# Decoder block: attention weights by quads, GpSimd division in cross-attention, W1 in chunks, lighter phase boundaries

### What is the reference?

```python
# self-attention, 16 heads of 32, relative positions on both sides
q, k, v = heads(x @ Wq + bq), heads(x @ Wk + bk), heads(x @ Wv + bv)
scores = (q k^T + q . pos_emb[l - r] + k . pos_emb[l - r]) / sqrt(32)
a = layernorm(softmax(scores) v @ Wo + bo + x) * gamma + beta
x = layernorm(x + a)
# cross-attention, 16 heads of 64, causal mask
q, k, v = x Wq + bq, ctx Wk + bk, ctx Wv + bv
w = softmax(where(causal, q k^T / sqrt(64), -inf))
x = layernorm(x + concat(w v) @ Wo + bo)
# 16 slots gather from the tokens, one expert per slot, tokens read the slots
o = slots + mha(slots, x, x; d_W*)
h = layernorm(o) * g + b                      # one row per expert e
o = o + (silu(h W1[e] + b1) * silu(h Wg[e] + bg)) W2[e] + b2
x = layernorm(x + mha(x, o, o; c_W*))
# W1, Wg: (16, 512, 2048); W2: (16, 2048, 512)
```

### What does the change do?

- Self-attention's three weights are stored on the host as (partition, quad, k x 128). The first quad's part of Wq is loaded ahead of x, that of Wk behind x, that of Wv behind the tables; the other three quads' parts follow behind the first cross-attention weights, and the second quad's projections wait for them.
- Other 512 x 512 weights are stored on the host so that each partition's row is one contiguous run.
- Cross-attention: GpSimd multiplies each tile of exponentials by its inverse sum before TensorE turns it. The inverses are taken in two halves. The spread, the transposes of the inverses, the copy of the raw context and its scaling are gone; ScalarE takes the context out of PSUM with its bias in one pass.
- Experts: W1 of expert 2 is loaded in four chunks, each as soon as expert 0 has used the same chunk; the first wide product no longer waits for the small setup of the phase, only the first narrow one does.
- Slots: one of VectorE's adds moves behind the first part of the norm, and the filler matmuls around it change in number.
- Every block is made without GpSimd's drain at its end, and the barrier between phases uses semaphores only.

```diff
-        wq, wk, wv, oc = (kept(keep, i) for i in range(4))
+        wq, wk, wv = (kept(keep, i).rearrange("p j (k n) -> p j k n", n=P) for i in range(3))
+        rows_wo, oc = kept(keep, 0), kept(keep, 3)
...
-        block = ctx.enter_context(nc.Block())
+        block = ctx.enter_context(nc.Block(no_gpsimd_drain=True))
...
+            def weights(n, w, first_quad):
+                part = slice(0, 1) if first_quad else slice(1, QUADS)
+                sp.dma_start(w[:, part, :, :].rearrange("p j k n -> p j (k n)"), dr["a_w" + n][:, part, :])\
+                    .then_inc(sem[f"a_w{n}_{'in' if first_quad else 'rest'}"], 16)
+
+            weights("q", wq, True)
             for k in range(K4):
                 sp.dma_start(xT[:, k, :], dr["xT"][:, k, :]).then_inc(sem[f"a_x_in{k}"], 16)
-                sp.dma_start(wq[:, k, :], dr["a_wq"][:, k, :]).then_inc(sem["a_wq_in"], 16)
...
+            weights("k", wk, True)
             sp.dma_start(emask[:, :, :], dr["emask"]).then_inc(sem["a_tables_in"], 16)
...
-            sp.dma_start(wk[:, :, :], dr["a_wk"]).then_inc(sem["a_wk_in"], 16)
-            sp.dma_start(wv[:, :, :], dr["a_wv"]).then_inc(sem["a_wv_in"], 16)
+            weights("v", wv, True)
...
+                if c == 0:
+                    for n, w in (("q", wq), ("k", wk), ("v", wv)):
+                        weights(n, w, False)
...
-            pe.wait_ge(sem["a_wq_in"], 16 * K4)
+            pe.wait_ge(sem["a_wq_in"], 16)
...
             def turn(n, i):
-                pe.wait_ge(sem["b_exped"], NP * n + i + 1)
+                pe.wait_ge(sem["b_normed"], NP * n + i + 1)
...
-            def inverses(n):
-                pe.wait_ge(sem["b_cx_raw"], n + 1)
-                pe.wait_ge(sem["b_invb"], n + 1)
-                for t in range(T4):
-                    mm = pe.transpose(ps_c[:, t * P:(t + 1) * P], invb[:, t, :, :].rearrange("p h d -> p (h d)"), ident)
-                mm.then_inc(sem["b_inv_ready"], 1)
...
-            def cx_raw(n):
+            def cx_out(n):
                 act.wait_ge(sem["b_cx_ready"], n + 1)
-                act.activation(cx2[:, n, :], ps_c[:, :], ACT.Copy).then_inc(sem["b_cx_raw"], 1)
...
+                act.activation(cx2[:, n, :], ps_c[:, :], ACT.Identity, bias=cols[:, n, 1:2]).then_inc(sem["b_cx_out"], 1)
...
-            def cx_scale(n):
-                dve.wait_ge(sem["b_inv_ready"], n + 1)
-                dve.tensor_tensor(cx2[:, n, :], ps_c[:, :], cx2[:, n, :], ALU.mult).then_inc(sem["b_cx_scaled"], 1)
+            def invert(n, half):
+                ticks = slice(4 * half, 4 * half + 4)
+                dve.wait_ge(sem["b_exped"], NP * n + 4 * half + 4)
+                dve.reciprocal(inv[n % 2][:, ticks], sm[n % 2][:, ticks]).then_inc(sem["b_inverse"], 1)
...
+        @block.gpsimd
+        def _(pool):
+            def norm(n, i):
+                if i % 4 == 0:
+                    pool.wait_ge(sem["b_inverse"], 2 * n + i // 4 + 1)
+                    pool.sem_inc(sem["b_pool_waited"], 1)
+                tile = sc[n % 2][i][:, 0:width(i)]
+                pool.tensor_scalar(tile, tile, inv[n % 2][:, i:i + 1], None, ALU.mult).then_inc(sem["b_normed"], 1)
+
+            for n in range(PAIRS):
+                for i in range(NP):
+                    norm(n, i)
...
-                fill(3 + 5 * n, 128)
+                fill(6 + 2 * n, 128)
...
-                if e >= 2:
+                if e == 2:
+                    for k in range(K4):
+                        sp.wait_ge(sem["d_first_chunk" if k < K4 - 1 else "d_wide"], k + 1 if k < K4 - 1 else 1)
+                        settle()
+                        sp.dma_start(w1[j][:, k, :], dr["w1"](e)[:, k, :]).then_inc(sem[f"d_w1_in{j}"], 16)
+                elif e > 2:
                     sp.wait_ge(sem["d_wide"], 2 * e - 3)
...
+                if e == 0:
+                    pe.wait_ge(sem["d_set"], 3)
...
-            pe.wait_ge(sem["d_set"], 3)
...
-        nc.all_engine_barrier()
+        nc.all_engine_barrier(sem_only=True)
```

More of the change, by code:

```diff
@@ L271, in project_qk @@
                     pe.wait_ge(sem["a_wk_in"], 16)
-                mm = pe.matmul(projected(g, which), (wq, wk)[which][:, k, j * P:(j + 1) * P], xT[:, k, :],
+                if k == 0 and g == 1:
+                    pe.wait_ge(sem[("a_wq_rest", "a_wk_rest")[which]], 16)
+                mm = pe.matmul(projected(g, which), (wq, wk)[which][:, j, k, :], xT[:, k, :],
                                start=(k == 0), stop=(k == K4 - 1))
@@ L280, in project_v @@
                     pe.wait_ge(sem["a_wv_in"], 16)
+                if g == 1 and t == 0:
+                    pe.wait_ge(sem["a_wv_rest"], 16)
                 if t == 0:
@@ L634, in _ @@
             steps(quad)
-A_SEMS = ["a_" + n for n in ["dve_waited", "pool_waited", "act_waited", "sp_waited", "wq_in", "wk_in", "wv_in", "cols_in", "tables_in",
+A_SEMS = ["a_" + n for n in ["dve_waited", "pool_waited", "act_waited", "sp_waited", "wq_in", "wk_in", "wv_in", "wq_rest", "wk_rest", "wv_rest", "cols_in", "tables_in",
                              "ident_in", "hi_stacked", "lo_stacked", "q_staged", "k_staged", "cx_out",
@@ L1121, in _ @@
                     if i == 2 and inside(n - 3):
-                        cx_raw(n - 3)
-                    if i == 4 and inside(n - 4):
-                        cx_out(n - 4)
+                        cx_out(n - 3)
                 if inside(n + 1):
@@ L1171, in _ @@
             dve.wait_ge(sem["b_const_in"], 48)
-            for n in range(PAIRS + 3):
+            for n in range(PAIRS + 1):
                 for half in (0, 4):
@@ L1176, in _ @@
                             add_max(n, i)
-                    if half == 0 and inside(n - 3):
-                        spread(n - 3)
                     if half == 0 and inside(n - 1):
-                        invert(n - 1)
+                        invert(n - 1, 1)
+                    if half == 4 and inside(n):
+                        invert(n, 0)
                     for i in range(half, half + 4):
@@ L1183, in _ @@
                             pt_out(n - 1, i)
-                        if i == 5 and inside(n - 3):
-                            cx_scale(n - 3)
+        @block.gpsimd
[9 more added lines that the diff above has]
+                    norm(n, i)
 Q_OF_PAIR = {2: [0, 1], 4: [2], 6: [3]}
-B_SEMS = ["b_" + n for n in ["dve_waited", "sp_waited", "q_out", "cx_raw", "cx_scaled", "cx_out", "score", "summed",
-                             "exped", "inverse", "invb", "inv_ready", "turned", "pt_out", "cx_ready"]]
+B_SEMS = ["b_" + n for n in ["dve_waited", "sp_waited", "pool_waited", "q_out", "cx_out", "score", "summed",
+                             "exped", "inverse", "normed", "turned", "pt_out", "cx_ready"]]
 SB = NS
@@ L1466, in _ @@
             link(dve.scalar_tensor_tensor(ho, o, ns[:, 6:7], rows["gamma"][:, :], ALU.subtract, ALU.mult))
+            dve.tensor_tensor(ob, ps_s[0:SB, 1, :], rows["b2"][:, :], ALU.add).then_inc(sem["f_ob"], 1)
             dve.wait_ge(sem["f_o_std"], 1)
@@ L1644, in wide @@
                 w = (w1, wg)[i][j]
-                pe.wait_ge(sem[f"d_w{'1g'[i]}_in{j}"], 16 * (e // 2 + 1 + j * MORE_PIECES[i]))
+                more = j * MORE_PIECES[i] + (K4 - 1) * (i == 0 and j == 0 and e >= 2)
+                pe.wait_ge(sem[f"d_w{'1g'[i]}_in{j}"], 16 * (e // 2 + 1 + more))
                 if e:
@@ L1651, in wide @@
                                        w[:, k, f * 512:(f + 1) * 512], start=(k == 0), stop=(k == K4 - 1))
+                    if (e, i) == (0, 0) and k < K4 - 1:
+                        mm.then_inc(sem["d_first_chunk"], 1)
                 mm.then_inc(sem["d_wide"], 1)
@@ L1989, in _ @@
                     .then_inc(sem["e_probs"], 1)
-D_SEMS = (["d_" + n for n in ["set", "part", "added", "sp_waited", "wide", "narrow", "pre", "pre_g",
+D_SEMS = (["d_" + n for n in ["set", "first_chunk", "part", "added", "sp_waited", "wide", "narrow", "pre", "pre_g",
                               "in", "turned", "prod", "exp", "one", "inv", "silu"]] + [f"d_w2_last{c}" for c in range(FQ)]
@@ L2015, in views @@
                             "d_cols", "c_cols")}
-    dr.update({"a_w" + n: chunks(t["a_w" + n]) for n in "qkv"})
+    dr.update({"a_w" + n: t["a_w" + n] for n in "qkv"})
     dr.update({
-        "xT": chunks(t["xT"][0]), "a_oc": chunks(t["ctxT"][0]), "b_wkv": lambda i: t["b_wkv"][i],
+        "xT": chunks(t["xT"][0]), "a_oc": rows_of(t["ctxT"]), "b_wkv": lambda i: t["b_wkv"][i],
         "a_band_q": scratch("band_q", (2, HQ, P, T4, WIN)), "a_band_k": scratch("band_k", (2, HQ, P, T4, WIN)),
         "b_k": lambda n: k2[n], "b_v": lambda n: v2[n], "b_wq": lambda n: t["b_wq"][n],
-        "na_wo": chunks(t["attn_Wo"]), "na_bo": bc(t["attn_bo"]), "gamma": bc(t["attn_ln_gamma"]), "beta": bc(t["attn_ln_beta"]),
-        "x": tile(t["x"]), "nb_wo": chunks(t["xattn_Wo"]), "nb_bo": bc(t["xattn_bo"]), "out": tile(out),
```

(23 more changed lines are left out.)

43 lines of the change are left out of this document (11 added, 32 removed).

### Where does the old version spend its time?

One profiled execution on the slowest core, in us unless ns is written; L12 is line 12 of the kernel. 1 busy time (PEld: TensorE's weight loads), 2 busy tenths in 40 slices (PEclk: granted clock), 3 DMA queues, 4 the chain that ended last, 5 costly groups with the idle time before them and its releaser, 6 DMA issues. The chain is left out here.

```text
span 1104.6 us, 12061 instructions; the slowest of 8 cores (1095.0 to 1104.6 us)
## 1 busy us (share of the span) xinstructions
PE 787.7 (71%) x4490; PEld 418.1 (38%) x4490; DVE 316.8 (29%) x847; ACT 247.2 (22%) x536; POOL 155.8 (14%) x137
## 2 busy tenths in 40 slices
PE   4888998988678799889885555545654555455787
PEld 2575776766447355436331111111111111111334
DVE  3424575645536476423210000000000000000015
ACT  1445556555212555213000000000000000000003
POOL 0015464654523000010000000000000000000101
PEclk9988999988795899999997677876777767676999
DMA  9599999999829711239899999999999999999991
GB/s 262 155 297 302 310 310 306 308 282 318 269 68 321 253 49 31 93 99 313 300 335 341 339 340 344 342 339 342 342 347 343 341 340 348 340 349 344 308 330 57
DMA packets 65545, 308.19 MB, mean 279 GB/s; under 512 B 6912, under 2 KB 7296, under 8 KB 58704
## 3 DMA queue, kind: packets, MB, share of 16 engines
q1 hardware_dynamic: 47472, 270.72, 74.0%
q10 hardware_dynamic: 18016, 36.70, 11.2%
HBM read 266.51 MB, written 40.89 MB: 278 GB/s over the span
## 5 line engine op out<-in xcount | busy, mean ns | idle before, releaser
L619 POOL TENSOR_SCALAR a_sc<-a_sc,a_inv 128x512 f32<-128x512 f32 x64 | 101.7, 1590 | 100.7 <-DVE a_inv L542 94.8
L1801 DVE COPY ctx<-d_ps_u 128x512 f32<-128x512 f32 x16 | 11.1, 692 | 341.1 <-PE d_ps_u L1650 341.1
L1979 POOL TENSOR_TENSOR tok<-tok,first_wg 128x512 f32<-128x512 f32 x4 | 4.9, 1266 | 538.2 <-DMA first_wg<-in_c_bo 538.2
L1916 ACT ACTIVATE ctx<-d_ps_u 128x512 f32<-128x512 f32 x16 | 9.6, 597 | 308.9 <-PE d_ps_u L1650 308.9
L1650 PE MATMUL d_ps_u<-next_wg,first_hT 128*32 128x512 f32 x256 | 42.9, 833 | 41.7 <-DMA next_wg<-in_e_Wg 41.7
L1680 PE MATMUL d_ps_p<-first_w,ctx 128*32 128x512 f32 x256 | 43.0, 833 | 36.1 <-DMA first_w<-in_e_W 34.5
L1650 PE MATMUL d_ps_u<-first_wg,first_hT 128*32 128x512 f32 x256 | 41.5, 807 | 38.1 <-DMA first_wg<-in_e_Wg 38.1
L1680 PE MATMUL d_ps_p<-keep,ctx 128*32 128x512 f32 x256 | 43.3, 830 | 33.6 <-DMA keep<-in_e_W 32.0
L1650 PE MATMUL d_ps_u<-first_w,first_hT 128*32 128x512 f32 x256 | 43.8, 847 | 30.6 <-DMA first_w<-in_e_W 28.6
L389 ACT ACTIVATE a_stage_q<-rows_sums 128x640 f32<-128x640 f32 x64 | 45.1, 705 | 87.7 <-PE rows_sums L252 54.2
L552 DVE COPY a_pt<-a_ps_t 128x512 f32<-128x512 f32 x64 | 44.1, 689 | 65.7 <-PE a_ps_t L233 64.9
(11 more groups left out here) (243 smaller groups left out, 1325.0 us busy)
## 6 DMA issues: line engine op xcount, KB each, us to landing
first_w<-in_e_W SPq DMA_DIRECT2D x16, 4096.0 KB, 67.5
first_wg<-in_e_Wg SPq DMA_DIRECT2D x8, 4096.0 KB, 67.3
next_w<-in_e_W SPq DMA_DIRECT2D x7, 4096.0 KB, 67.4
next_wg<-in_e_Wg SPq DMA_DIRECT2D x7, 4096.0 KB, 67.5
keep<-in_e_W SPq DMA_DIRECT2D x6, 4096.0 KB, 67.6
band_q<-a_stage_q SPq DMA_DIRECT2D x64, 272.0 KB, 7.0
band_k<-a_stage_k SPq DMA_DIRECT2D x64, 272.0 KB, 10.1
a_rk<-band_k ACTq DMA_DIRECT2D x16, 1024.0 KB, 10.9
```

Of the source, the lines that this page charges most:

```text
L619: pool.tensor_scalar(sc[i % SC][:, :], sc[i % SC][:, :], inv[:, i:i + 1], None, ALU.mult).then_inc(sem["a_normed"], 1)
L1801: dve.tensor_copy(pre[:, 1, :], ps_u[:, 1, :]).then_inc(sem["d_pre_g"], 1)
```

### What were the times without the change?

| | |
|---|---|
| median of 3 runs | 1098.15 us (1095.9 to 1101.74) |
| profiled execution | 1106.43 us, span of its slowest core 1104.6 us |
| spans of the 8 cores | 1095.0 to 1104.6 us |
| PE / PEld busy | 787.7 us (71%) / 418.1 us (38%) |
| DVE / ACT / POOL busy | 316.8 us (29%) / 247.2 us (22%) / 155.8 us (14%) |
| DMA | 308.19 MB, mean 279 GB/s |
| where the chain that ended last lies | from 539 us to the end nearly all in the experts' phase and its tail |

### What was predicted before the run?

It took TensorE as the limit in cross-attention and DMA in the experts; 2.5 + 5.1 + 2.5 + 3 + 2 = 15 us saved, less 1 us charged for GpSimd, gave 1084 us, with 1072 to 1097 holding it 8 times in 10.

### What happened to the run time?

The kernel now needs 1.2% less time.

The kernel after took 1086.68 us (median of 6 runs, 1084.12 to 1096.89) against 1100.69 us before (median of 6 runs). The ratio is 0.988 with an interval of 0.9843 to 0.9918, so it is about 13 us faster. The prediction was 1084 us, with a range of 1072 to 1097.

A forecast was written before the change was run, and what follows sets the result against it.

The forecast's parts named there:

- five terms and one charge: Whole kernel: savings of 2.5, 5.1, 2.5, 3 and 2 us, sum 15, against 1 us for turns waiting on GpSimd.
- the main term: Cross-attention, limited by TensorE: 32 transposes fewer save 5.1 us of its busy time, and the stage's end about 2.5.
- 2.5 us of tail: End of cross-attention: one transpose group and two passes of 684 and 711 ns leave the last chain, about 2.5 us.
- 1 us for waits on GpSimd: Cross-attention: GpSimd's division, about 8 us a pair against 9 to 10 available, barely fits; 1 us charged in all.
- Contiguous weights: Weights stored as contiguous rows: said to lie off the path, with no saving counted.
- the case in which narrow tiles cost as much as wide ones: Cross-attention: GpSimd needs 12.8 us a pair, the stage grows 3 us, about 1112 us in all; slower had chance 0.07.
- Three boundaries at 1 us each: Three phase boundaries ahead of the experts' stream, each costing about 2.5 us: without drains 1 us off each, 3 in all.
- The start: First 12 us, TensorE idle: 0.75 MB less ahead of the first projections saves 2 to 4 us, taken as 2.5.
- The experts' stream: Window at 540 us, 264 GB/s against 341: a hole of 2.3 us that chunks of W1 mostly close, taken as 2.
- savings ahead of the stream shift the end: Stages ahead of the experts' steady weight stream: what is saved there should shift the kernel's end one for one.

### Why was the prediction right, and where a step of it missed?

The forecast was 1084 us, faster, as the sum of five terms and one charge. The kernel took 1086.68 us, 13 us less than before. The direction, the range and the main term held; one term was not there, one that was put at nothing gave 1 to 3 us, one was undersized, and one thing that the change could have cost was not seen.

**The main cause is cross-attention.** GpSimd's division takes the 32 transposes of the inverses from TensorE, and the spread, the scaling and a second ScalarE pass from the others. From its first scores to the next phase, cross-attention went from 124.4 to 114.8 us in the traces. Put into the kernel before alone, with 16 cheap matmuls that compute nothing behind it to move a fetch of instructions out of a tight loop, this part gave a ratio of 0.9899 on a chip where the whole change gave 0.9887: 11.3 us (6.6 to 15.9) of 12.6. The forecast had 5.1 us of TensorE's busy time and 2.5 us of tail, less 1 us for waits on GpSimd: 6.6 together. A pause at the scores of the third pair, which has another cause, is a part of the 9.6 us. Without it the stage went from 120.5 to 113.0 us, and to 113.7 and 114.2 in two executions of the part alone: 6.3 to 7.5 us less. So mechanism and size of this term held.

**Contiguous weights: put at nothing, and this step failed.** The forecast said that they lie off the path. But TensorE stood still at the scores of the third pair, for 3.7 us in the mean of the cores before and 0.8 after. It waited there for keys whose load was queued behind 2 MB of weights (issued at 360.17 us, landed 17.0 us later, scores at 377.22). With those weights as contiguous rows their load took 15.0 to 19.9 us where it had taken 20.2 to 22.4. The pause stayed at 1.7 us or more in the mean in every kernel without such rows and was 1.1 or less in every kernel with them. That the keys are what it waited for is read from these times; no record names the releaser.

**GpSimd was no brake.** The forecast scaled 1590 ns for 512 columns by width to 8 us a pair and charged 1 us for waits. The tiles took 607, 930, 1245 and 1568 ns, about 287 ns and 2.5 ns per column, 8.7 us a pair. The fixed part is small, so the case in which narrow tiles cost as much as wide ones (1112 us) did not come. TensorE's weight loads waited 2.7 us for GpSimd in the whole stage of the slowest core, its matmuls 0.2. For two-input adds, the Trainium skill's page GPSIMD Engine Reference (section 3.1) measures GpSimd at about twice VectorE's time; here the division took 1583 ns at 512 columns and VectorE's copy of the same size 690, a ratio of 2.3.

**Three boundaries at 1 us each: this step failed.** The forecast read 2.5 us of idle TensorE behind the barrier as the boundary's price and took 1 us off each of three for the missing drain. With the lighter boundaries alone the kernel took 1111.27 us against 1111.10 (ratio 0.9979, 0.9932 to 1.0025), and TensorE's idle time was 2.5 us there on all eight cores, as before. At the boundary behind self-attention it was 1.1 us in both kernels. Of those 2.5 us, 1.5 were the last scaling and bias passes on other engines; the step from the last work of any engine to TensorE's next matmul was 1.0 us before and 1.0 us after. TensorE's wait there was the lateness of the last engine plus the barrier.

**The start.** The forecast gave 2.5 us for 0.75 MB less ahead of the first projections. The first bands of relative scores came 2.2 us earlier in the traces, but with the start's new order alone the kernel took 0.9952 of before, 5.3 us less (3.2 to 7.3). The term was undersized by the time, and the half that is missing from the traces has no shown cause.

**The experts' stream.** The forecast took 2 us of a 2.3 us hole. The opening window moved 388 GB/s on one core where it had moved 264 on another. In the mean of the eight cores the 10 us behind the first product went from 276 to 313 GB/s, and the 60 us from 10 us ahead of it from 329 to 338, worth 1.6 us at most: the hole became smaller and was not closed. With W1 in chunks, the later wait and the slots' reordering alone the kernel took 0.9959 of before with an interval that includes 1, so its worth in time is not settled. That savings ahead of the stream shift the end was borne out within the noise: with 16 cheap matmuls added, the way from cross-attention's first scores to the experts was 4.2 us shorter in the traces, and the end came 5 to 8 us earlier.

**What the forecast did not see.** With the cross-attention part alone the kernel was only 0.9968 to 0.9984 of before, although its stage was 7.3 to 9.3 us shorter. The slots' phase behind it grew from 51.6 to 58.4 and 59.5 us: on six of eight cores TensorE stopped for 3.4 to 5.1 us amid 128 tiny matmuls without a wait, the granted clock fell to 0.71, and the loads that follow that product started late. Sixteen useless matmuls of 1.2 us together ahead of it removed the pause and gave back 6.2 us. The whole change shows no such pause on any of the eight cores. Which of its other parts moved the fetch out of the way was not tried; had it stayed, it would have cost about half of the gain, as an estimate from these runs. So that the sum came out near the truth is in part luck: 3 us for boundaries that gave nothing stood against 1 to 3 us from the contiguous rows that were not counted, and this loss was avoided by the place of the other instructions.

**What stays open.** The parts add up to more than the whole: 11.3, 5.3, 4.6 and 2.3 us for cross-attention, the start, the experts and the boundaries, 23.5 together, against 12.6 to 13. The intervals of the last two include a gain of nothing, and those of the first two are 9 and 4 us wide. The traces agree better with the whole: the experts' first product came 13.7 us earlier, 5.4 of it ahead of cross-attention, 9.6 within it and 1.3 lost behind it, but of the 5.4 only 2.2 us at the bands are clear of what self-attention varies by. By its trace, cross-attention's part with the 16 matmuls is worth 4.7 us up to the experts, below even the lower end of its timed interval (6.6), and that is not explained.

### What carries over to other kernels?

A wait at a phase's barrier is not the barrier's price: look for the last instruction of any engine ahead of it, and price the barrier from there. When a part makes its own stage shorter and the whole does not follow, compare the stages behind it, and look for idle time that the trace puts down to no semaphore. It had two causes here: a late load in a queue behind a large one, and a late fetch of instructions. So look first whether a load that the engine needs lands when the pause ends. After removing or adding instructions, look at the tightest loops of tiny instructions in the same engine's stream: a handful of cheap instructions ahead was worth about 6 us here. A layout that makes one load faster also helps what is queued behind it. Time a part and the whole on the same chip, for the stream's rate alone moved 5 us here.

### What did the hardware show that was not expected?

- Instructions come by DMA and can be late. The page counts 36 instruction packets of together 0.59 MB on one queue, 16 KB each. In the paused kernel two of them moved at 509.6 and 513.0 us, the first within the pause from 507.30 to 512.07 us in a burst that began at 506.15; in the one with 64 instructions more ahead they moved at 504 and 521 us, and the burst of 516.30 ran through. That the pause is the wait for such a block is inferred from this and from the padding's effect; no record names it. The Trainium skill's page Runtime: NRT & Kernel Launch (section Instruction fetch mechanics) has the sequencer fetch blocks of 16 KiB, 256 instructions, through a DMA queue of its own, which agrees with the packets' size; it also calls the cost of crossing a block mostly hidden, and here it was 3.4 to 5.1 us where a burst of 128 loads and matmuls met a DMA at 0.96 share.
- The clock makes such a pause longer. Behind the pause the granted clock was 0.71 over 6 us, a mix of its two levels of 1.2 and 2.4 GHz, and eight matmuls took 4.85 instead of 3.61 us. At the end of cross-attention four matmuls behind 2.48 us of idleness took 3.65 us, with a granted clock of 0.57 from 485 to 489 us, and five behind 1.01 us took 2.38, with 1.00 from 471 to 475 us. The Trainium skill's page TensorE: Matmul & The Clock Gate (Part 1) has the clock at one of two levels by how busy TensorE was, and by that rule the trace agrees.
- The rate of the saturated DMA stream went with the chip: four kernels on one chip moved 345 to 347 GB/s on all eight cores, five on two others 341 to 344, the same kernel among both. A difference of 3 GB/s is 4.6 us over the experts.
- A float32 matmul that is no transpose appears twice in TensorE's stream. With 128 weight columns and 16 data columns one pass took 151 ns; with 32 weight columns, 37 ns (1.19 us for 32).
